# Experts' stage with four pairs to a beat, two pairs to a PSUM bank and copies of 512 columns

## What was changed

A beat now takes four blocks (a quad) in place of two. Two blocks share one PSUM bank for turned rows, for gate and up, and for the results; the four turned hidden tiles share one bank. DVE's copy of turned rows, ACT's copy of results and ACT's copy of turned hidden values are 512 columns wide, and silu takes two blocks at once. SyncE's loads, their order and their waits stay as they are.

```diff
--- before.py
+++ after.py
@@ -57,9 +57,10 @@
 SUBS = TOKENS * TOPK // HALF + EXPERTS
 BLOCKS = SUBS // 2
 DUOS = BLOCKS // 2
+QUADS = BLOCKS // 4
 NG = 8
+NQ = NG // 2
 NB = 8
-NW = 4
 
 
 C_ID, C_HM, C_IOTA, C_DEST, C_TRI, C_END = 0, 128, 136, 200, 204, 332
@@ -204,12 +205,12 @@
         xb = part(2, NG, 2, ROW)
         yb = part(2, NB, DIM)
         w2_sb = part(2, NB, 2, DIM)[0:INNER]
-        gu_now = part(2, NW, 2, 4 * INNER)
+        gu_now = part(2, 4, 2, 4 * INNER)
         ids = sb("ids", [1, SUBS], I32)
-        xbT = part(2, NW, 2, P)
-        silu = sb("silu", [P, 2, INNER])
-        hid = sb("hid", [P, 2, INNER])
-        hidT = sb("hidT", [INNER, 2, P])
+        xbT = part(2, 4, 2, P)
+        silu = sb("silu", [P, 4, INNER])
+        hid = sb("hid", [P, 4, INNER])
+        hidT = sb("hidT", [INNER, 4, P])
 
 
         NRES = TILES
@@ -223,7 +224,7 @@
         ps_s, ps_t = bank[2:4], bank[4:6]
         o_view = ps_o[:, 0:PAIRS * 2 * (HD + 1)].rearrange("p (h d) -> p h d", d=HD + 1)
         RANK = 256 + EXPERTS
-        pp_xT, pp_gu, pp_hT, pp_y = bank[0:2], bank[2:4], bank[4:6], bank[6:8]
+        pp_xT, pp_gu, pp_hT, pp_y = bank[0:2], bank[2:4], bank[4], bank[6:8]
 
 
         const_in = sem("const_in"); weights_in = sem("weights_in"); later_in = sem("later_in"); pos_in = sem("pos_in")
@@ -278,10 +279,10 @@
 
             eng.sem_inc(passed, 1)
 
-        def duo_experts(engine, duo):
+        def experts_of(engine, first, n):
 
             _, experts = nc.values_load_multi_w_load_instructions(
-                ids[0:1, bass.ds(duo * 4, 4)], (engine,), min_val=0, max_val=EXPERTS - 1,
+                ids[0:1, bass.ds(first, n)], (engine,), min_val=0, max_val=EXPERTS - 1,
                 skip_runtime_bounds_check_because="a column's number of the 64 that max_index searched, or a blank row's zero")
             return experts
 
@@ -368,7 +369,7 @@
             def load_down(rnd, u):
 
                 duo = rnd * NG + u
-                experts = duo_experts(mybir.EngineType.SP, duo)
+                experts = experts_of(mybir.EngineType.SP, duo * 4, 4)
                 for j in range(2):
                     n, b = (2 * u + j) % NB, duo * 2 + j
 
@@ -472,8 +473,9 @@
 
             with pool.Fori(0, DUOS // NG) as rnd:
                 for u in range(2 * NG):
-                    pool.wait_ge(yb_ready, rnd * (2 * NG) + (u + 1))
-                    alone(pool)
+                    if u % 2 == 0:
+                        pool.wait_ge(yb_ready, rnd * NG + (u // 2 + 1))
+                        alone(pool)
                     g.indirect_dma_start(
                         res_d, bass.IndirectOffsetOnAxis(ap=xb[:, u // 2, u % 2, COL_DEST:COL_DEST + 1].bitcast(I32), axis=0),
                         yb[:, u % NB, :], None, bounds_check=TOKENS * TOPK - 1, oob_is_err=False).then_inc(y_scattered[u % NB], 16)
@@ -601,50 +603,48 @@
             pipeline(act, step)
 
 
-            def turned_hidden(duo, j):
-                b = duo * 2 + j
-                act.wait_ge(hT_done, b + 1)
-                reached(act, y_done, (b - 1) * 2)
-                a.copy(hidT[:, j, :], pp_hT[j][0:INNER, 0:P]).then_inc(hidT_ready, 1)
-
-            def fetch_weights(duo, u, j, experts):
-                b = duo * 2 + j
-                reached(act, gu_done, (b - NW + 1) * 2)
-                a.copy(gu_now[:, (2 * u + j) % NW, 1, :],
+            def turned_hidden(quad):
+                act.wait_ge(hT_done, quad + 1)
+                reached(act, y_done, quad * 8)
+                a.copy(hidT[:].rearrange("p j t -> p (j t)"), pp_hT[0:INNER, :]).then_inc(hidT_ready, 1)
+
+            def fetch_weights(quad, j, experts):
+                reached(act, gu_done, (quad - 1) * 8 + (j // 2 + 1) * 4)
+                a.copy(gu_now[:, j, 1, :],
                        gu_sb[:, bass.ds(experts[2 * j + 1], 1)].rearrange("p e c n -> p (e c n)")).then_inc(gu1_ready, 1)
 
-            def gated(duo, j):
-                b = duo * 2 + j
-                act.wait_ge(gu_done, (b + 1) * 2)
-                reached(act, hid_ready, b - 1)
-                a.activation(silu[:, j, :], pp_gu[j][:, 0:INNER], ACT.Silu).then_inc(silu_ready, 1)
-
-            def result(duo, u, rnd, j):
-                b, n = duo * 2 + j, (2 * u + j) % NB
-                act.wait_ge(y_done, (b + 1) * 2)
-
-                reached(act, y_scattered[n], (rnd * (2 * NG // NB) + 2 * u // NB) * 16)
-                a.copy(yb[:, n, :], pp_y[j][:, 0:DIM]).then_inc(yb_ready, 1)
-
-            def duo_beat(at):
+            def gated(quad, s):
+                act.wait_ge(gu_done, quad * 8 + (s + 1) * 4)
+                reached(act, hid_ready, (quad - 1) * 4 + (s + 1) * 2)
+                a.activation(silu[:, 2 * s:2 * s + 2, :],
+                             pp_gu[s][:, 0:4 * INNER].rearrange("p (j n) -> p j n", j=2)[:, :, 0:INNER], ACT.Silu).then_inc(silu_ready, 1)
+
+            def result(quad, u, rnd, s):
+                n = (4 * u + 2 * s) % NB
+                act.wait_ge(y_done, quad * 8 + (s + 1) * 4)
+                for k in range(n, n + 2):
+                    reached(act, y_scattered[k], (rnd * (2 * NG // NB) + 4 * u // NB) * 16)
+                a.copy(yb[:, n:n + 2, :].rearrange("p n d -> p (n d)"), pp_y[s][:]).then_inc(yb_ready, 1)
+
+            def quad_beat(at):
                 new, mid, old = at(0), at(1), at(2)
                 if old:
-                    for j in range(2):
-                        turned_hidden(old[0], j)
+                    turned_hidden(old[0])
                 if new:
-                    experts = duo_experts(mybir.EngineType.Activation, new[0])
-                for j in range(2):
+                    experts = experts_of(mybir.EngineType.Activation, new[0] * 8, 8)
+                for s in range(2):
+                    if mid:
+                        gated(mid[0], s)
                     if new:
-                        fetch_weights(new[0], new[1], j, experts)
-                    if mid:
-                        gated(mid[0], j)
+                        for j in range(2 * s, 2 * s + 2):
+                            fetch_weights(new[0], j, experts)
                 if old:
-                    for j in range(2):
-                        result(*old, j)
+                    for s in range(2):
+                        result(*old, s)
 
             act.wait_ge(ids_in, 16)
             act.wait_ge(gu_in, 16 * 8)
-            duos(act, duo_beat)
+            quads(act, quad_beat)
 
 
             for n in range(NB):
@@ -859,40 +859,41 @@
             pipeline(dve, step, first.n, CHAIN_FULL)
 
 
-            def turned_rows(duo, u, j):
-                b = duo * 2 + j
-                dve.wait_ge(xbT_done, b + 1)
-                reached(dve, gu_done, (b - NW + 1) * 2)
-                v.tensor_copy(xbT[:, (2 * u + j) % NW].rearrange("p c t -> p (c t)"), pp_xT[j][:, 0:DIM]).then_inc(xbT_ready, 1)
-
-            def fetch_weights(duo, u, j, experts):
-                b = duo * 2 + j
-                reached(dve, gu_done, (b - NW + 1) * 2)
-                v.tensor_copy(gu_now[:, (2 * u + j) % NW, 0, :],
+            def turned_rows(quad, s):
+                dve.wait_ge(xbT_done, quad * 2 + s + 1)
+                reached(dve, gu_done, (quad - 1) * 8 + (s + 1) * 4)
+                v.tensor_copy(xbT[:, 2 * s:2 * s + 2].rearrange("p j c t -> p (j c t)"), pp_xT[s][:]).then_inc(xbT_ready, 1)
+
+            def fetch_weights(quad, j, experts):
+                reached(dve, gu_done, (quad - 1) * 8 + (j // 2 + 1) * 4)
+                v.tensor_copy(gu_now[:, j, 0, :],
                               gu_sb[:, bass.ds(experts[2 * j], 1)].rearrange("p e c n -> p (e c n)")).then_inc(gu0_ready, 1)
 
-            def hidden(duo, u, j):
-                b = duo * 2 + j
-                dve.wait_ge(silu_ready, b + 1)
-                reached(dve, hT_done, b - 1)
-                v.scalar_tensor_tensor(hid[:, j, :], pp_gu[j][:, INNER:2 * INNER], xb[:, u, j, COL_W:COL_W + 1],
+            def hidden(quad, u, j):
+                dve.wait_ge(silu_ready, quad * 2 + j // 2 + 1)
+                reached(dve, hT_done, quad)
+                up = j % 2 * 2 * INNER + INNER
+                v.scalar_tensor_tensor(hid[:, j, :], pp_gu[j // 2][:, up:up + INNER],
+                                       xb[:, 2 * u + j // 2, j % 2, COL_W:COL_W + 1],
                                        silu[:, j, :], ALU.mult, ALU.mult).then_inc(hid_ready, 1)
 
-            def duo_beat(at):
+            def quad_beat(at):
                 new, mid = at(0), at(1)
                 if new:
-                    experts = duo_experts(mybir.EngineType.DVE, new[0])
-                    for j in range(2):
-                        turned_rows(new[0], new[1], j)
-                for j in range(2):
+                    experts = experts_of(mybir.EngineType.DVE, new[0] * 8, 8)
+                for s in range(2):
                     if new:
```

(111 more changed lines are left out.)

## The program it belongs to

```python
# x: [32, 64, 256] after attention, layernormed -> hidden_states
top_v, top_i = top_k(softmax(x @ gate_weight.T), 4)      # 64 experts
top_v = top_v / clip(top_v.sum(-1, keepdims=True), 1e-12)
combine = zeros((T, 64)).at[arange(T)[:, None], top_i].add(top_v)
def body(acc, expert):
    w1, w2, we = expert                                  # [192, 256], [256, 96], [T]
    gate, up = split(x @ w1.T, 2, axis=-1)               # 96 each
    h = silu(gate) * up @ w2.T
    return acc + h * we[:, None], None
```

## Baseline

| what | value |
|---|---|
| median of 3 runs | 489.82 us (488.03 to 493.56) |
| the profiled execution's own time | 486.26 us |
| its span | 484.0 us |
| mean granted TensorE clock | 0.878 |
| busy in the span: PE, DVE, ACT, POOL | 377.6, 316.4, 264.9, 239.2 us |
| 240 to 265 us: PE busy, granted clock | 17.07 of 25.00 us, 0.57 |
| 300 to 400 us: PE busy, granted clock | 93.22 of 100.00 us, 1.00 |
| 455 to 484 us (adding the results): PE busy | 0 us |
| 300 to 400 us: DMA share of time | 0.87 |

### Its profile

How to read it: one execution, slowest core, us unless ns; L and a number is a source line. 1 busy time by engine, 2 the same in 40 slices (tenths; PEclk the granted TensorE clock), 3 DMA queues, 4 the chain that set the end, 5 groups by cost and what they waited for, 6 DMA issues and landing times.

```text
span 484.0 us, 14215 instructions
## 1 busy us (share of the span) xinstructions
PE 377.6 (78%) x3904; PEld 274.5 (57%) x3904; DVE 316.4 (65%) x1102; ACT 264.9 (55%) x775; POOL 239.2 (49%) x318
## 2 busy tenths in 40 slices
PE   4799979898997898998774049999899989899100
PEld 2477667676765676776563027766566657677000
DVE  4366688878788878788676526555556555565097
ACT  5466656575565556575332127776767667677100
POOL 4443445576455765457333514656455655565300
PEclk9799999799799899799765559999999999999655
DMA  7999833344244501101111258998888888777399
GB/s 199 347 336 337 288 115 100 149 177 160 81 150 150 179 27 49 49 22 46 45 35 47 75 160 227 280 272 253 262 269 262 261 247 235 217 205 188 100 415 359
DMA packets 68142, 89.26 MB, mean 184 GB/s; under 512 B 10742, under 2 KB 60681, under 8 KB 67089
## 3 DMA queue, kind: packets, MB, share of 16 engines
q1 hardware_dynamic: 54944, 64.69, 44.5%
q0 software_dynamic: 7680, 16.93, 9.5%
q10 hardware_dynamic: 5488, 7.28, 4.2%
HBM read 57.07 MB, written 35.98 MB: 192 GB/s over the span
## 4 chain that ended last, share of the span: by engine, by line
PE 31%; SPq 20%; issue 19%; DVE 17%; DMA 4%; POOL 4%; ACT 3%; POOLq 1%; DVEq 0%; ACTq 0%
PE bank L924 21%; SPq L377 12%; PE bank L928 5%; PE bank L956 4%; SPq L366 3%; SPq L283 3%; DVE shared L722 2%; POOL rstd L420 2%; DVE gu_sb L900 2%; DMA gu_sb<-res_d 1%; POOL rows_d L435 1%; DMA shared<-rows_d 1%; DVE gu_sb L908 1%; DVE gu_sb L904 1%; ACT shared L488 1%
## 5 line engine op out<-in xcount | busy, mean ns | idle before, releaser
L924 PE MATMUL bank<-shared 128*64 128x18 f32 (+2 forms) x2304 | 151.6, 298 | 2.0 <-DVE attn L808 0.8
L477 POOL DMA_INDIRECT res_d<-shared x96 | 94.1, 981 | 80.1 <-ACT shared L627 63.9
L924 PEld LDWEIGHTS bank<-shared 128*64 128x64 f32 (+1 forms) x2304 | 106.9, 140 | 36.2 <-issue 24.9
L435 POOL DMA_INDIRECT rows_d<-rows,slot_i x64 | 62.9, 983 | 77.4 <-DVE slot_i L856 64.1
L928 PE MATMUL bank<-const,shared 128*128 128x128 f32 x288 | 54.9, 302 | 33.5 <-DMA shared<-rows_d 22.8
L613 ACT COPY shared<-gu_sb 128x384 f32 x96 | 48.4, 506 | 30.5 <-DMA ids<-rows_d 15.9
L866 DVE COPY shared<-bank 128x256 f32<-128x256 f32 x96 | 36.6, 420 | 43.3 <-PE bank L928 42.2
L928 PEld LDWEIGHTS bank<-const,shared 128*128 128x128 f32 x288 | 32.8, 149 | 56.0 <-issue 49.8
L716 DVE TENSOR_REDUCE mx<-bank 128x8 f32<-128x512 f32 x64 | 43.8, 685 | 31.0 <-PE bank L924 31.0
L878 DVE SCALAR_TENSOR_TENSOR hid<-bank,shared,silu 128x96 f32<-128x96 f32 x96 | 30.1, 314 | 37.3 <-ACT silu L620 35.4
L924 PE MATMUL bank<-shared,hidT 96*64 96x256 f32 x384 | 50.8, 380 | 0.7 <-ACT hidT L608 0.3
(11 more groups left out here) (118 smaller groups left out, 580.0 us busy)
## 6 DMA issues: line engine op xcount, KB each, us to landing
shared<-in_w SPq DMA_DIRECT2D x192, 96.0 KB
rows_d<-blank SPq DMA_DIRECT2D x8, 1560.0 KB, 13.0
shared<-rows_d SPq DMA_DIRECT2D x48, 260.0 KB, 3.5
gu_sb<-in_gu SPq DMA_DIRECT2D x8, 1536.0 KB
gu_sb<-res_d SPq DMA_DIRECT2D x8, 512.0 KB, 12.1
gu_sb<-res_d ACTq DMA_DIRECT2D x8, 512.0 KB, 12.4
out<-gu_sb ACTq DMA_DIRECT2D x8, 256.0 KB, 8.5
x_all<-in_x SPq DMA_DIRECT2D x1, 1792.0 KB, 10.0
```

What stands on the lines that cost most here:

```text
L435: g.indirect_dma_start(rows_d, bass.IndirectOffsetOnAxis(ap=slot_i[:, q, k:k + 1], axis=0), rows[:, q, k, :], None).then_inc(scattered[q], 16)
L477: g.indirect_dma_start(res_d, bass.IndirectOffsetOnAxis(ap=xb[:, u // 2, u % 2, COL_DEST:COL_DEST + 1].bitcast(I32), axis=0), yb[:, u % NB ...
L924: return t.matmul(out, lhsT, rhs, start=start, stop=stop)
```

## Expected

The prediction took SyncE's in-order loads as the bound, closing a loop of 10.7 us a quad through the first down product. It summed 490 + 79 (loop) + 6 (fill and drain) + 5 (clock) = 580 us, range 548 to 622.

## On the chip

Change in run time: +24.2%.

| | before | after |
|---|---|---|
| median | 487.88 us (486.07 to 493.56, 10 runs) | 605.95 us (603.47 to 611.1, 10 runs) |
| ratio | | 1.242 (95% interval 1.237 to 1.247) |
| span of the profiled execution | 484.0 us | 606.0 us |
| mean granted TensorE clock | 0.878 | 0.804 |
| 320 to 400 us: PE busy, clock, DMA share | 73.22 us, 1.00, 0.87 | 53.40 us, 0.79, 0.55 |

The changed kernel is 24% slower.

The account below looks back on a forecast made before the run.

Parts of the forecast that it names:

- The bound before: Experts' stage, 318 to 436 us: SyncE's queue sets the beat, 3.46 us, no data engine does; wider copies save nothing.
- The loop: Experts' stage from beat 3: first down product, four weight loads, rows landed, transposes, gate-up, first down product; 3.8 us more each beat.
- The size of the loop at full clock: Experts' stage: the closed loop takes 10.7 us a quad, where two beats took 6.93.
- The terms for SyncE and the DMA: In the loop: four weight loads issued 1.92, rows issued and landed 3.5, wakings 0.3 us.
- The terms for PE: In the loop: two pairs' transposes 0.66, four hidden transposes 0.76, four gate-up products 3.04, first down product 0.52 us.
- The clock: PE idles 3.5 us a beat in the experts' stage, so its clock may fall; 5 us added for part of this.
- about 620: Whole kernel's time in us if the clock falls for good.
- Fill and drain: Start and end of the experts' stage: longer fill and drain, four scatters behind the last copy instead of two; 6 us more.
- 79 us were given: Experts' stage: the loop's 3.8 us more in each of 21 beats, 79 us.
- not 490 us: Whole kernel before the change: the 490 us from which the forecast sum starts.

## Review

### Why the prediction was right, and which term was mis-sized

The main cause of the measured outcome, 605.95 us where the kernel before took 487.88: SyncE issues the rows of the second duo (two blocks of 128 rows, one load) of a quad (two duos, the work of a beat) behind down weights whose buffers are freed only by the down products at the end of the beat just before. So PE waits 3.1 to 4.1 us for these rows in each of 21 beats, and works at a lower clock after each wait; the beat takes 12.07 us. With rows loaded four duos ahead instead of two, and twelve places for them instead of eight, the same beat of four took 494.99 us.

- **The bound before.** The prediction said that SyncE's queue set the beat and no engine with data work did, and that faster copies would therefore be worth nothing. Right: with rows loaded four duos ahead and twelve places, so that SyncE waits for nobody, the beat of four took 6.94 us against 6.93 for two beats of the kernel before, although ACT's busy time in a stretch of 80 us fell from 54.1 to 46.2 us.
- **The loop.** It said that from beat 3 on a loop closes: first down product, four weight loads, rows of the second duo, transposes, gate and up, first down product. Right: the trace has it in 21 beats, with PE idle for 3.1 to 4.1 us in each, where 3.5 was forecast. Rows three duos ahead of the down weights instead of two took the time to 561.32 us; more places for rows without loading them earlier left it at 606.45 us (one run).
- **The size of the loop at full clock.** Forecast 10.7 us. With PE kept busy (clock 1.00) the beat took 10.33 us and was set by PE's added products, so the loop itself is no longer than that. The terms for SyncE and the DMA, 1.92 + 3.5 + 0.3 = 5.7 us, came out at 5.6 in the mean. The terms for PE, 0.66 + 0.76 + 3.04 + 0.52 = 4.98 us, were added up from records that overlap; in the chain of waits the same work takes 4.32 us at the full clock. By these rows the loop at full clock is about 9.9 us.
- **The clock: the mis-sized term.** The prediction gave the clock 5 us, "for a part of this", and put "about 620" on a lasting fall. The measured beat was 12.07 us, and PE's part in it 6.46 us in the mean where it takes 4.32 at the full clock: 2.1 us a beat, 43 us over 20 beats. A run bears this out: with ten products that nothing reads filling PE's wait the clock in the stage rose from 0.79 to 1.00 and the 20 beats took 206.5 us instead of 241.4, so the lower clock cost at least 35 us. Behind each wait the first four records of transposes took 0.97 to 1.11 us instead of 0.66, and the granted clock was 0.57 in the 6.3 us behind one. The Trainium skill, page "TensorE: Matmul & The Clock Gate", section "HAM oscillation — how this bites in real kernels", describes a matmul loop that waits 3 to 5 us for a DMA in every tile and starts each next tile at half clock; the trace here agrees, with waits of 3.1 to 4.1 us and that clock of 0.57 behind one.
- **Fill and drain.** Forecast 6 us; measured 3 at the start of the stage and 11 at its end. Of these 11, 4 are GpSimd's last scatters, 1.29 us each: the last ends 7.1 us after the last copy of results, 3.5 before the change. The other 7 or 8 lie before the last copy.

The miss of 26 us is thus: clock 38 more than given, fill and drain 8 more, first stage 5 later; against them 19 less for the loop at full clock (20 beats of 3.0 us more than before, where 79 us were given), 2 for the kernel before (487.88 and not 490 us), and 4 because the spans differ by 122 us and the medians by 118. With the clock's 35 us of the run in place of 43, both the first number and the 19 are 8 smaller. That PE's terms were too large covered part of the clock's cost, which is luck: with 4.32 us in place of 4.98 the forecast would have been 14 us lower.

Below the main loop lay two more, and neither was in the prediction. With rows three duos ahead and eight places the kernel took 561.32 us, held by the scatters that free a place; with twelve places 509.53 us, held by two sets of weight loads ahead of the rows. Each came to light only when the one above it was opened. With rows four duos ahead and twelve places 6 us of the loss stay, about 4 of them in the scatters at the end.

What stays open: the 5 us by which the first stage ended later in the profiled execution. No run changed it, and its end varied by 8.6 us between the profiled executions.

### What to carry to other kernels

When a beat is made larger, count every buffer and every look-ahead in beats, not in items: the room for eight blocks' down weights was four beats and is two now, and a look-ahead of two duos, which was two beats, is one. Then follow the in-order issue queue: a load with free buffers waits behind one that has none. The Trainium skill, page "DMA: Bandwidth & Descriptors", section "Rules for kernel authors", advises to issue a DMA early and wait on its semaphore late; the runs here put a number to "early", 606 us with two duos ahead, 510 with three and 495 with four, all with twelve places for rows. And a forecast with a repeated wait of some 4 us on PE needs the matmul terms behind the wait sized by rows at the lower clock: here 6.46 us in the mean, not 4.32.

### What the runs showed of the hardware that was not expected

- Work added to an engine made the kernel faster: ten products a beat that nothing reads took 25 us off the time (605.95 to 580.63 us), since they held the granted clock at 1.00 where it was 0.79.
- Neighbouring beats differed with the same instructions and a wait of the same kind, 11.5 and 12.6 us in turn. Of this 1.1 us, 1.0 lies in PE's part behind the wait (5.84 and 6.88 us); what makes it alternate no run shows. In the stretches of the trace, the clock was 0.80 in the shorter (372.41 to 383.93 us) and 0.77 in the longer (383.93 to 396.53 us):

```profile
372.41:383.93 11.52, 7.67 (x61) 5.62 (x61) 3.26 (x10) 3.94 (x9) 4.06 (x5) 0.80 0.55 162
383.93:396.53 12.60, 8.72 (x60) 6.29 (x61) 3.35 (x10) 3.94 (x9) 3.94 (x5) 0.77 0.51 148
```

- Within the longer beat the clock was 0.57 for the 6.3 us behind the wait and 1.00 in the next 2.5 us:

```profile
383.93:390.20 6.27, 6.27 (x42) 4.92 (x44) 1.48 (x5) 1.72 (x4) 1.00 (x2) 0.57 0.49 152
390.20:392.70 2.50, 2.45 (x22) 1.37 (x18) 1.88 (x6) 2.19 (x5) 0.00 (x0) 1.00 0.20 59
```
